# A decoder in one kernel: half 0's scan among the experts, fewer fillers, infinities on one engine, the last expert added from PSUM

### What is the reference?

```
x = x + attention(ln(x))                 # layer 0, causal, 16 heads
x = x + cross_attention(ln(x), context)  # layer 0
x = x + experts0(ln(x))                  # 8 gated experts and a shared one: silu(x W1) * (x W3) @ W2
# layer 1: a scan over the 64 positions of each sequence
s_t = s_(t-1) @ A.T + u_t,  u = ln(x) @ B.T
y = layernorm(gelu(s @ C.T)) * gamma + beta
x = x + nan_to_num(y, nan=0, posinf=1e6, neginf=-1e6)
x = x + cross_attention1(ln(x), context) # layer 1, 8 heads
x = x + experts1(ln(x))                  # 8 experts, each token goes to one: gelu(x W1) @ W2
```

### Which lines change?

- Start: half 0's transposes stand ahead of the fillers, and three fillers are left of eight. The tile that the fillers multiply lies at the other end of XT.
- Scan: `inject(0)` and the six `widen(0, ...)` stand among half 1's experts on TensorE, and the copies of the states among `gate0` on VectorE. The two normalisations around the scan stand elsewhere: VectorE takes `ln_apply(4, 0)` straight after `ln_moments(4, 0)`, and `states_moments(0)` ahead of `ln_apply(3, 1)`. Half 1's scan has `keys_values1(15)` between its steps; 13 and 14 precede it.
- Infinities: `subtract_low` is gone from GpSimd; VectorE makes -1e6 where the value is below the smallest float and adds it in one more operation. `add_bias` stands earlier on GpSimd.
- Last expert of layer 1: no `copy_ys`; five groups of tiles in banks 0 to 4, added from PSUM, one transfer out for each group, the last of them issued by ScalarE.
- The calls of the experts of layer 0 and of the cross attention of layer 1 are in another order on TensorE, ScalarE and VectorE.

Not shown are the like moves of calls in ScalarE's list, in the first experts and in the cross attention of layer 1.

```diff
-        warm = XT[:, 0:P]
+        warm = XT[:, N - P:N]
...
+        LAST = ((0, 0, 2), (1, 2, 2), (2, 4, 2), (3, 6, 1), (4, 7, 1))
...
-            for t in range(NT):
-                sp.wait_ge(m_done, t + 1)
-                sp.dma_start(out.rearrange("b s d -> (b s) d")[t * P:(t + 1) * P, :], X[:, t, :]
-                             ).then_inc(st_out, 16)
-            sp.wait_ge(st_out, 16 * NT)
+            for k, (b, t0, n) in enumerate(LAST[:-1]):
+                sp.wait_ge(m_done, k + 1)
+                sp.dma_start(tokens(out)[:, t0:t0 + n, :], X[:, t0:t0 + n, :]).then_inc(st_out, 16)
+            sp.wait_ge(st_out, 16 * len(LAST))
...
             root(3, 1)
             root(4, 0)
-            subtract_low(0)
             root(5, 0)
+            add_bias(0)
             root(4, 1)
-            subtract_low(1)
             root(5, 1)
+            add_bias(1)
...
-            fill(8)
-            for h in range(2):
-                transpose_xn(0, h, h)
+            transpose_xn(0, 0, 0)
+            fill(3)
+            transpose_xn(0, 1, 1)
...
+            def down1_last():
+                pe.wait_ge(m_gelu, 4 * E1)
+                pe.wait_ge(m_ys, 2 * (E1 - 2) + 1)
+                for b, t0, n in LAST:
+                    for t in range(t0, t0 + n):
+                        for f in range(F1):
+                            last = mm(bank[b][:, (t - t0) * P:(t - t0 + 1) * P], hid[:, (E1 - 1) % 2, f, t * P:(t + 1) * P],
+                                      W2b[:, E1 - 1, f, :], start=(f == 0), stop=(f == F1 - 1))
+                    last.then_inc(m_down, 1)
...
+            down0(1, 1)
+            transpose_xn(3, 0, 7)
             up0_first(1, 4)
-            gate_transpose(1)
-            down0(1, 1)
+            inject(0)
             down0(1, 2)
-            up0_third(1, 4)
+            widen(0, 0)
+            down0(1, 3)
+            widen(0, 1)
             up0_third(1, 5)
-            down0(1, 3)
+            widen(0, 2)
+            down0(1, 4)
+            widen(0, 3)
             up0_first(1, 5)
+            widen(0, 4)
+            up0_third(1, 6)
+            widen(0, 5)
             up0_first(1, 6)
-            up0_third(1, 6)
-            transpose_xn(3, 0, 7)
-            down0(1, 4)
             down0(1, 5)
...
             down0(1, 8)
-            widen(0, 3)
-            widen(0, 4)
-            widen(0, 5)
+            read_out(0)
             keys_values1(8)
-            read_out(0)
             keys_values1(9)
             keys_values1(10)
             keys_values1(11)
             keys_values1(12)
+            keys_values1(13)
+            keys_values1(14)
             transpose_xn(3, 1, 6)
-            keys_values1(13)
             inject(1)
             widen(1, 0)
             widen(1, 1)
-            keys_values1(14)
             widen(1, 2)
+            keys_values1(15)
             widen(1, 3)
             widen(1, 4)
             widen(1, 5)
             read_out(1)
             transpose_xn(4, 0, 0)
-            keys_values1(15)
...
+            k, (b, t, n) = len(LAST) - 1, LAST[-1]
+            act.wait_ge(m_done, k + 1)
+            act.dma_start(out.rearrange("b s d -> (b s) d")[t * P:(t + 1) * P, :], X[:, t, :]).then_inc(st_out, 16)
...
                 if step == 0:
-                    V.tensor_scalar(low[:, cut, :], gb, -FMAX, CLAMP, ALU.is_lt, ALU.mult).then_inc(s_gelu[h], 1)
+                    V.tensor_scalar(lo, gb, -FMAX, -CLAMP, ALU.is_lt, ALU.mult)
...
                 if step == 2:
-                    then(V.tensor_scalar(mask, gb, 0.0, 0.0, ALU.mult, ALU.is_equal))
+                    V.tensor_scalar(mask, gb, 0.0, 0.0, ALU.mult, ALU.is_equal)
+                    then(V.tensor_tensor(ga, ga, lo, ALU.add))
...
                 if step == 4:
-                    dve.wait_ge(s_low[h], 1)
...
+            def add_last():
+                e = E1 - 1
+                for k, (b, t0, n) in enumerate(LAST):
+                    dve.wait_ge(m_down, 2 * e + k + 1)
+                    for t in range(t0, t0 + n):
+                        last = V.scalar_tensor_tensor(X[:, t, :], bank[b][:, (t - t0) * P:(t - t0 + 1) * P],
+                                                      rt[:, 9, t, e:e + 1], X[:, t, :], ALU.mult, ALU.add)
+                    last.then_inc(m_done, 1)
...
             gate0(1, 2)
+            ln_apply(3, 0)
             gate0(1, 3)
-            ln_apply(3, 0)
-            gate0(1, 4)
-            gate0(1, 5)
-            gate0(1, 6)
             state(0, 0)
             state(0, 1)
-            gate0(1, 7)
+            gate0(1, 4)
             state(0, 2)
-            gate0(1, 8)
             state(0, 3)
             state(0, 4)
             state(0, 5)
+            gate0(1, 5)
             state(0, 6)
+            gate0(1, 6)
+            gate0(1, 7)
+            gate0(1, 8)
             ln_moments(3, 1)
+            states_moments(0)
             ln_apply(3, 1)
-            states_moments(0)
...
             ln_moments(4, 0)
+            ln_apply(4, 0)
             states_moments(1)
-            ln_apply(4, 0)
```

More of the change, by code:

```diff
@@ L295, in decoder_kernel @@
         s_gelu = pair_of("s_gelu")
-        s_low = pair_of("s_low")
         c_q = pair_of("c_q")
@@ L496, in _ @@
                 pool.wait_ge(kb_late, NPAIR + 1 + g2)
[L498 to L501, removed]
             def add_part(h, e, t):
@@ L541, in _ @@
             add_part(0, 3, 0)
+            add_part(0, 3, 1)
             root(2, 1)
-            add_part(0, 3, 1)
             add_part(0, 3, 2)
@@ L565, in _ @@
             add_part(0, 8, 3)
+            root(3, 0)
             add_part(1, 0, 0)
@@ L569, in _ @@
             add_part(1, 0, 3)
-            root(3, 0)
             add_part(1, 1, 0)
@@ L612, in _ @@
             weigh_probs(2)
-            add_bias(0)
-            add_bias(1)
             weigh_probs(3)
@@ L1139, in _ @@
             cross0_scores(1)
+            down0(0, 2)
             up0_third(0, 4)
-            down0(0, 2)
             up0_first(0, 5)
@@ L1148, in _ @@
             up0_third(0, 6)
+            up0_first(0, 7)
             down0(0, 4)
-            up0_first(0, 7)
+            up0_first(0, 8)
             down0(0, 5)
-            up0_first(0, 8)
+            down0(0, 6)
             up0_third(0, 7)
-            down0(0, 6)
             transpose_xn(2, 1, 7)
@@ L1157, in _ @@
             gate(1)
+            up0_first(1, 0)
             up0_third(1, 0)
-            up0_first(1, 0)
             down0(0, 7)
             down0(0, 8)
-            up0_third(1, 1)
             up0_first(1, 1)
             up0_first(1, 2)
+            up0_third(1, 1)
+            up0_third(1, 2)
+            up0_first(1, 3)
             down0(1, 0)
-            up0_first(1, 3)
-            up0_third(1, 2)
+            gate_transpose(1)
             up0_third(1, 3)
+            up0_third(1, 4)
+            down0(1, 1)
+            transpose_xn(3, 0, 7)
             up0_first(1, 4)
-            gate_transpose(1)
-            down0(1, 1)
+            inject(0)
             down0(1, 2)
-            up0_third(1, 4)
+            widen(0, 0)
+            down0(1, 3)
+            widen(0, 1)
             up0_third(1, 5)
-            down0(1, 3)
+            widen(0, 2)
+            down0(1, 4)
+            widen(0, 3)
             up0_first(1, 5)
+            widen(0, 4)
+            up0_third(1, 6)
+            widen(0, 5)
             up0_first(1, 6)
-            up0_third(1, 6)
-            transpose_xn(3, 0, 7)
-            down0(1, 4)
             down0(1, 5)
+            up0_third(1, 7)
             up0_first(1, 7)
             down0(1, 6)
-            inject(0)
-            up0_third(1, 7)
-            widen(0, 0)
             up0_first(1, 8)
-            widen(0, 1)
             up0_third(1, 8)
             down0(1, 7)
-            widen(0, 2)
             down0(1, 8)
-            widen(0, 3)
-            widen(0, 4)
-            widen(0, 5)
+            read_out(0)
             keys_values1(8)
-            read_out(0)
             keys_values1(9)
@@ L1223, in _ @@
             queries1(1, 0)
-            scores1(3)
             queries1(1, 1)
             queries1(1, 2)
+            queries1(1, 3)
+            scores1(3)
             transpose_probs1(0)
-            queries1(1, 3)
+            scores1(4)
             weigh_values1(0)
             transpose_probs1(1)
-            scores1(4)
             scores1(5)
             transpose_probs1(2)
+            project_out(0)
+            scores1(6)
             weigh_values1(1)
-            project_out(0)
+            scores1(7)
             transpose_probs1(3)
-            scores1(6)
-            scores1(7)
             weigh_values1(2)
@@ L1242, in _ @@
             weigh_values1(3)
+            transpose_probs1(5)
             project_out(2)
-            transpose_probs1(5)
             weigh_values1(4)
+            transpose_probs1(6)
             project_out(3)
             weigh_values1(5)
-            transpose_probs1(6)
```

(68 more changed lines are left out.)

### What does the profiler show before the change?

One profiled execution on the slowest core, in us unless ns is written; L12 is line 12 of the kernel. 1 busy time (PEld: TensorE's weight loads), 2 busy tenths in 40 slices (PEclk: granted clock), 3 DMA queues, 4 the chain that ended last, 5 costly groups with the idle time before them and its releaser, 6 DMA issues.

```text
span 272.7 us, 5234 instructions
## 1 busy us (share of the span) xinstructions
PE 253.9 (93%) x1832; PEld 175.1 (64%) x1836; DVE 186.1 (68%) x629; ACT 147.5 (54%) x307; POOL 86.9 (32%) x141
## 2 busy tenths in 40 slices
PE   8999999999889999999999749999998999999993
PEld 8745588776845556756664322668886566677782
DVE  4347888689867547474237958868555688889964
ACT  1566746443654398867754244474636845444541
POOL 7742995001010147577753232084131000000000
PEclk9999999999999999999997977999999999999999
DMA  5789910034611000000000000000000000000002
GB/s 147 144 231 258 300 44 2 0 77 125 185 42 38 0 1 2 1 0 0 2 2 0 0 0 0 5 0 2 7 2 0 0 0 4 0 0 2 1 0 77
DMA packets 22038, 11.62 MB, mean 43 GB/s; under 512 B 11016, under 2 KB 21005, under 8 KB 22013
## 3 DMA queue, kind: packets, MB, share of 16 engines
q1 hardware_dynamic: 21117, 11.01, 15.7%
q0 software_dynamic: 80, 0.20, 0.8%
q10 hardware_dynamic: 816, 0.10, 0.2%
HBM read 8.68 MB, written 2.62 MB: 41 GB/s over the span
## 4 chain that ended last, share of the span: by engine, by line
PE 77%; DVE 8%; issue 4%; ACT 4%; DMA 4%; POOL 1%; POOLq 0%; DVEq 0%; ACTq 0%
PE bank L1005 11%; PE bank L993 9%; PE bank L883 5%; PE bank L858 5%; PE bank L864 5%; PE bank L742 4%; PE bank L763 4%; PE bank L631 3%; PE bank L940 3%; PE bank L919 3%; PE bank L663 2%; PE bank L666 2%; PE bank L749 2%; PE bank L683 2%; DMA v_scratch<-QKVT 2%
## 5 line engine op out<-in xcount | busy, mean ns | idle before, releaser
L511 POOL TENSOR_TENSOR X<-X,att 128x128 f32<-128x128 f32 x72 | 30.3, 457 | 20.3 <-ACT att L1430 20.3
L432 POOL TENSOR_TENSOR rs<-rs,halves 128x4 f32<-128x4 f32 x14 | 14.3, 1021 | 64.9 <-DVE rs L1686 58.9
L1005 PE MATMUL bank<-Wb,att 128*128 128x128 f32 x256 | 30.7, 277 | 0.0
L993 PE MATMUL bank<-XT,Wb 128*128 128x512 f32 x64 | 30.0, 600 | 0.7 <-ACT XT L1285 0.7
L1005 PEld LDWEIGHTS bank<-Wb,att 128*128 128x128 f32 x256 | 29.7, 192 | 1.4 <-issue 1.4
L1863 DVE SCALAR_TENSOR_TENSOR att<-bank,cols,att 128x512 f32<-128x512 f32 x18 | 13.5, 750 | 15.1 <-PE bank L883 6.8
L1470 ACT ACTIVATE att<-bank 128x512 f32<-128x512 f32 x32 | 18.7, 599 | 8.7 <-PE bank L993 8.6
L1430 ACT ACTIVATE att<-bank,comb 128x128 f32<-128x128 f32 x72 | 20.0, 371 | 5.5 <-PE bank L883 4.6
L883 PEld LDWEIGHTS bank<-W2a,att 128*128 128x128 f32 x144 | 18.2, 191 | 6.0 <-issue 4.5
L1478 ACT ACTIVATE big<-bank 128x512 f32<-128x512 f32 x16 | 9.6, 597 | 20.7 <-PE bank L1005 20.7
L1999 DVE SCALAR_TENSOR_TENSOR X<-big,rt,X 128x128 f32<-128x128 f32 x64 | 17.7, 347 | 3.9 <-ACT big L1478 3.7
(11 more groups left out here) (229 smaller groups left out, 511.2 us busy)
## 6 DMA issues: line engine op xcount, KB each, us to landing
Wb<-in_L_ffn_W SPq DMA_DIRECT2D x1, 1024.0 KB, 5.4
Wb<-in_L_ffn_W SPq DMA_DIRECT2D x8, 128.0 KB, 4.8
X<-in_x SPq DMA_DIRECT2D x2, 256.0 KB, 3.1
k_scratch<-QKVT SPq DMA_DIRECT2D x1, 512.0 KB, 2.6
q_scratch<-QKVT SPq DMA_DIRECT2D x1, 512.0 KB, 3.4
Wb<-k_scratch SPq DMA_DIRECT2D x1, 512.0 KB, 4.8
v_scratch<-QKVT SPq DMA_DIRECT2D x1, 512.0 KB, 5.4
V<-q_scratch SPq DMA_DIRECT2D x1, 512.0 KB, 5.9
```

Of the source, the lines that this page charges most:

```text
L511: nc.gpsimd.tensor_tensor(X[:, h * HT + t, :], X[:, h * HT + t, :], part0[:, i % 2, t, :], ALU.add).then_inc(f_acc, 1)
L993: mm(bank[i % 4][:, :], W1b[:, e, f * P:(f + 1) * P], XT[:, half(h)], start=True, stop=True).then_inc(m_up, 1)
L1005: last = mm(bank[4 + h][:, t * P:(t + 1) * P], hid[:, e % 2, f, tile], W2b[:, e, f, :], start=(f == 0), stop=(f == F1 - 1))
```

### How fast was the old version?

| | |
|---|---|
| median of 3 runs | 273.59 us (272.68 to 275.58) |
| the profiled execution's own time | 274.64 us |
| its span | 272.7 us |
| TensorE busy | 253.9 us, 93% |
| VectorE busy | 186.1 us, 68% |
| ScalarE busy | 147.5 us, 54% |
| GpSimd busy | 86.9 us, 32% |

### Did it help?

The kernel now needs 1.5% less time.

The changed kernel takes 271.39 us (median of 21 runs, 267.82 to 275.68), the kernel before in the same series 275.44 us (21 runs). The ratio is 0.9846, 95% interval 0.9814 to 0.9878: 1.5% faster, about 4.2 us.

What follows compares the result with a forecast made beforehand. The prediction took TensorE, busy 253.9 of 272.7 us, to bound the kernel. Start 1.3, middle 4 and end 1.4 sum to 6.7 us, from 273.6 to 266.9 us; it predicted 267.0 us, range 263.8 to 271.3 us.

Steps and rivals of the forecast that it cites:

- the start: Before the first transposes: five of eight filler matmuls leave the path, so the projections' stores and loads come 1.3 us earlier.
- the end: Last expert of layer 1: the last copy and three of four additions behind it leave the path, about 1.4 us.
- the middle: Both scan halves up to the cross attention: clock, idle time and earlier normalisation, less a small loss, 4 us in all.
- The middle, first term: Half 0's scan placed among half 1's experts, whose matmuls cover its round trips: about 1.5 us of clock and idle time go.
- The middle, second term: Normalisation before half 0's cross attention follows GpSimd's root at once, 3.1 us earlier; TensorE had idled 3.24 us for it.
- The infinities: Handling infinities on VectorE adds one 512-wide sum, about 0.7 us, and drops a wait on GpSimd: a small loss.
- The order of the cross attention: Reordered cross attention of layer 1: worth between -0.5 and +0.5 us, counted as nothing.
- The strongest way to the other side: Scan round trips among the experts delay VectorE and TensorE about 0.9 us at each of seven steps: 277 us; slower 0.04.

### Why was the prediction right in direction and too large in size?

It said 267.0 us, 6.7 us faster, by the start (1.3 us), the end (1.4 us) and the middle (4 us), the stretch from the experts of layer 0 through the two halves of the scan to the cross attention. The kernel became about 4.2 us faster (the ratio, 0.9846, puts it at 269.4 us against the 273.6 us that the forecast started from): the main cause is the two ends, and the middle was mis-sized. The 269.4 us lie inside the range of 263.8 to 271.3 us, but by the width of the range: what was forecast for the middle of the kernel did not come. (The changed kernel's own median, 271.39 us, is from a series in which the kernel before took 275.44 us.)

- **The start**: five of eight filler matmuls leave the path, 1.3 us. Right, and a little small: VectorE's moments behind half 1's experts start 1.55 us earlier in the profile.
- **The end**: the last expert's copy and three additions leave the path, 1.4 us. Right, and small too: the time from TensorE's last matmul to the span's end fell by 1.8 us. The span also ends sooner after the last addition, 2.3 us instead of 2.75 us, with five transfers out, the last issued by ScalarE, where SyncE issued eight.
- **Both together** are the main cause of the gain: the kernel before with these two parts alone took 0.9881 of its time, 3.3 us less; the whole change takes 0.9846. To all the rest of the change about 1.0 us is left.
- **The middle, first term**: "about 1.5 us of clock and idle time go", because half 0's scan had shown the lower clock behind it; some lower clock behind half 1's scan was expected to stay. This step failed. The dip was real, but the order did not fix it: in an execution of the kernel before with only the start and the end changed, and TensorE just as thinly busy, the clock stayed at full speed there, and the stretch from half 1's experts (VectorE's moments behind them) to the first maximum of the cross attention's scores took 26.45 us instead of 28.06 us. With the new order the dip is not gone but moved: in the changed kernel's profile, and in those of three variants of it without fillers, the clock stood at 1.00 from 140 to 150 us and fell between 150 and 155 us, in half 1's scan. In the changed kernel, with TensorE busy 0.91 of 2.00 us as that scan begins (148 to 150 us), scan and queries ran at half clock from 150 us on. Fillers that kept the clock up there shortened the stretch from 27.68 to 25.42 us. So the dip behind half 0's scan cost 1.6 us before, and the one in half 1's scan cost 2.3 us after.
- **The middle, second term**: half 0's normalisation starts 3.1 us sooner, and all of it was counted, because TensorE idled 3.24 us for it. This step failed too. It does start sooner, and the queries with it by 3.6 us, but TensorE's wait was on the path for some 0.3 us only: the first maximum of the cross attention, on VectorE, waited 0.23 us for TensorE before, and behind that stood VectorE's own list, half 1's states, their sum and their normalisation. From the moments of half 1's read-out to that maximum the time fell by 1.54 us (12.44 to 10.90 us): 1.0 us by the normalisation, which left that list, 0.3 us by the infinities, 0.3 us where VectorE had waited for TensorE, less 0.15 us of a new wait for a root. That the list binds is shown by two runs: with fillers in the scan, and with ScalarE's copies moved, the scores were ready 2.83 and 1.65 us before the maximum, and it still came at 10.90 us. Put back alone in the changed kernel, the old place costs 3.05 us of that list and about 3.0 us of the kernel (ratio to before 0.9956), but by another way: GpSimd's bias sum, which the change had moved ahead of half 1's root, then holds that root up and VectorE waits 2.20 us for it.
- **The infinities**, counted as a small loss, were a gain of 0.3 us to VectorE's list behind half 1's read-out. One operation of it, the mask of finite values, took 1.37 us beside GpSimd's subtraction and 0.43 us without it (rows in the last section), which outweighs the added sum of 0.69 us.
- **The order of the cross attention**, counted as nothing, brought nothing clear: 25.99 us from the first maximum on against 25.63 us before, and 25.59 us in two variants of the changed kernel.
- **With the scan at full clock** in both (in the new order by the fillers), the new order of the middle is worth 26.45 - 25.42 = 1.0 us up to the first maximum. The queries of the old order still ran at half clock in that execution; at full clock they could have saved the old order some 0.3 us, since its first maximum waited 0.27 us for TensorE. So 0.7 to 1.0 us, near the 1.0 us that the two ratios leave for it, where 4 us were forecast. This rests on single profiled executions and two ratios whose intervals overlap.
- **The strongest way to the other side**, that the scan's round trips hold up the experts, did not come about (it was put at 277 us): of the 1.77 us that the start had won by the projections (9.35 against 11.12 us), 1.55 us were still there behind the experts (142.65 against 144.20 us).

The step that failed is thus the size of the middle, 4 us where about 1 us came: a wait of TensorE, the busiest engine, was taken for the path, and a dip of the clock seen once for a cost of the order.

The Trainium skill ("TensorE: Matmul & The Clock Gate", Part 1) says that the clock is low by default, that activity lifts it, and that what the chip observes is not tied to a kernel's start. The traces show the clock at 1.00 and 0.50 in the windows, falling behind thin work and coming back while TensorE is busy (166 to 168 us in the changed kernel), which agrees with the second; that the low clock is the default no run here shows, since the clock is at 1.00 in the first 4 us of both profiles. The last would let one order of work lose its clock in one execution and keep it in the next, as seen here, but no run shows that this is the reason.

### What carries over to other kernels?

A wait of the busiest engine is on the path only if what follows it waits for that engine and for nothing later: look at the first instruction of the next stage and who released it, here a maximum on VectorE. Before a dip of the clock is counted as a cost of an order, see it in a second execution; and where thin work is moved or filled, ask which stage becomes thin next, because fillers in half 1's scan won 2.3 us and the wait behind it lost 2.6 us. And where two engines come level, as TensorE's scores and VectorE's list did here within 0.05 us, an experiment on one of them alone shows little: look for runs in which the other is clearly early.

### What did the runs show of the hardware?

The granted clock is not a property of the program. Executions of the changed kernel took 267.82 us at a mean granted clock of 1.000, 267.96 us at 0.987 and 271.39 us at 0.968. In single executions of kernels that are alike up to 140 us, it fell or did not fall between 80 and 90 us (0.83 with fillers in the scan, 1.00 over the same time in the changed kernel).

The clock also stood low while TensorE was fully busy. In the changed kernel it fell at 150 us and came back at 167 us, and in this window, as in the next, TensorE counts as busy all the time:

```profile
162.00:164.00 2.00, 2.00 (x3) 0.67 (x2) 1.81 (x6) 0.48 (x1) 0.05 (x1) 0.50 0.00 0
```

An operation of VectorE and one of GpSimd took longer where the other engine worked beside it. The mask of finite values, 128x512, took 1.37 us while GpSimd subtracted 128x512 values in 1.38 us (kernel before, from 165.10 us), and 0.43 us where GpSimd had nothing to do (changed kernel):

```profile
165.39 1.37 DVE L1901 TENSOR_SCALAR QKVT<-XN 128x512 int32<-128x512 f32 x1
```

```profile
164.12 0.43 DVE L1909 TENSOR_SCALAR QKVT<-XN 128x512 int32<-128x512 f32 x1
```

The same sum of a bias on GpSimd, 128x512, took 1.26 us while VectorE idled (156.03 us in the changed kernel) and 2.03 us where VectorE's products of 128x128 ran beside it at first (with half 0's normalisation put back). No run isolates why.
